# Two sum-and-route stages in another order, and one weight load moved into the stage before it

**Trace summary.** The page is one execution under the profiler, slowest core; times in us unless marked ns, Lnnn a source line. Parts: engine busy times, 40 slices in busy tenths (PEclk is TensorE's granted clock), DMA queues, the critical chain, the costliest instruction groups (busy, mean ns, idle before and its releaser), DMA issues. The chain is left out here.

```text
span 2174.4 us, 46650 instructions
## 1 busy us (share of the span) xinstructions
PE 1962.2 (90%) x16922; PEld 1494.7 (69%) x16922; DVE 1122.8 (52%) x3351; ACT 963.5 (44%) x2533; POOL 606.0 (28%) x917
## 2 busy tenths in 40 slices
PE   6999999988999998799988876988899999959995
PEld 3477777855777777466655655874567777859994
DVE  5388883275888835110025544108578883433333
ACT  2388882145888832111112331214578883211110
POOL 2022221066111115311115343116711111433332
PEclk9999999999999999799999987999989999979997
DMA  3185523000644221423322654631010004131114
GB/s 113 32 233 155 167 84 102 1 10 8 182 119 119 61 79 42 124 98 104 104 83 79 179 166 130 207 109 49 1 43 22 22 12 156 50 123 49 49 45 132
DMA packets 158562, 197.93 MB, mean 91 GB/s; under 512 B 15443, under 2 KB 132142, under 8 KB 158348
## 3 DMA queue, kind: packets, MB, share of 16 engines
q1 hardware_dynamic: 145912, 168.26, 25.4%
q0 software_dynamic: 11616, 26.26, 3.4%
q10 hardware_dynamic: 820, 0.57, 0.1%
HBM read 120.33 MB, written 88.64 MB: 96 GB/s over the span
## 5 line engine op out<-in xcount | busy, mean ns | idle before, releaser
L1052 ACT ACTIVATE att_pr<-all_h,att_nmax 128x512 f32<-128x512 f32 (+3 forms) x768 | 420.1, 550 | 16.8 <-DVE att_nmax L1004 16.8
L1118 PEld LDWEIGHTS att_t_ps<-all_ident,att_pr 64*128 64x128 f32 x3840 | 153.4, 139 | 61.3 <-DVE att_pt L1015 27.7
L2023 PE MATMUL exp_f_h_ps<-exp_f_xs_t,cw_f_w 128*128 128x512 f32 (+1 forms) x512 | 173.4, 499 | 1.5 <-DVE exp_f_xs_t L2061 1.5
L1317 PE MATMUL out_y_ps<-outw_wo,mem_qt 128*128 128x256 f32 x768 | 174.3, 380 | 0.0
L2035 PE MATMUL exp_f_y_ps<-cw_f_w,exp_f_hid 128*128 128x256 f32 x768 | 168.4, 380 | 0.0
L1118 PE MATMUL att_t_ps<-all_ident,att_pr 64*128 64x64 f32 x3840 | 163.9, 225 | 1.2 <-DVE att_pt L1015 0.5
L2091 ACT ACTIVATE exp_f_hid<-exp_f_h_ps 128x512 f32<-128x512 f32 (+1 forms) x128 | 62.4, 490 | 216.8 <-PE exp_f_h_ps L2023 216.8
L2035 PEld LDWEIGHTS exp_f_y_ps<-cw_f_w,exp_f_hid 128*128 128x128 f32 x768 | 145.2, 190 | 19.2 <-issue 0.5
L967 POOL COPY att_rexp<-att_rinv 128x512 f32<-128x512 f32 x96 | 58.6, 610 | 355.6 <-DVE att_rinv L1019 281.7
L1317 PEld LDWEIGHTS out_y_ps<-outw_wo,mem_qt 128*128 128x128 f32 x768 | 144.0, 190 | 19.1 <-issue 0.8
L2244 PEld LDWEIGHTS til_f_ab_ps<-til_f_xs_t,til_f_now 128*128 128x128 f32 x1248 | 148.3, 195 | 5.5 <-DVE til_f_xs_t L2311 3.5
(11 more groups left out here) (404 smaller groups left out, 3927.3 us busy)
## 6 DMA issues: line engine op xcount, KB each, us to landing
sorted_c<-all_zero SPq DMA_DIRECT2D x8, 2056.0 KB, 13.3
sorted_f<-all_zero SPq DMA_DIRECT2D x8, 2056.0 KB, 12.1
cw_f_w<-in_L_ffn_w_dram SPq DMA_DIRECT2D x16, 1024.0 KB, 8.7
cw_f_w<-in_L_ffn_W_dram SPq DMA_DIRECT2D x12, 1024.0 KB, 5.8
band<-rev SPq DMA_DIRECT2D x2, 4096.0 KB, 18.7
tw_f_wab<-in_L_ffn_w_dram SPq DMA_DIRECT2D x2, 4096.0 KB, 20.2
com_f_rows<-expert_f SPq DMA_DIRECT2D x12, 512.0 KB, 6.4
tw_c_xs<-sorted_c SPq DMA_DIRECT2D x39, 128.5 KB, 2.6
```

What stands on the lines that cost most here:

```text
L1052: nc.scalar.activation(pr[u % 4][:, hh, at], sc[u % 4][:, hh, at], ACT.Exp, scale=-1.0, bias=nmax[:, b, q, h:h + 1], accum_out=rsum[:, b, ...
L1118: last = nc.tensor.transpose(t_ps[e % 2][:, half, WIDE * hh + kb, :], pr[u % 4][d, hh, P * kb:P * (kb + 1)], c.ident[d, d])
L1317: nc.tensor.matmul(y_ps[b % 2][:, q, :], c.out_t[:, p, P * at:P * (at + 1)], wo[:, p, :], start=(p == 0), stop=False)
L2023: last = nc.tensor.matmul(h_ps[f % 4][:, 0:cap], w1_sb[n][:, k, P * f:P * (f + 1)], xs_t[n][:, k, :], start=(k == 0), stop=(k == KD - 1))
```

**Timings so far.**

| what | value |
|---|---|
| time, median of 3 runs | 2174.52 us |
| the profiled execution's own time | 2176.12 us |
| its span in the profile | 2174.4 us |
| TensorE matmul busy (PE) | 1962.2 us (90%) |
| TensorE weight load busy (PEld) | 1494.7 us (69%) |
| VectorE busy (DVE) | 1122.8 us (52%) |
| ScalarE busy (ACT) | 963.5 us (44%) |
| GpSimd busy (POOL) | 606.0 us (28%) |
| first sum-and-route stage, 1118 to 1210 us | PE busy 72.42 us, granted clock 0.89 |
| second sum-and-route stage, 1284 to 1350 us | PE busy 36.41 us, granted clock 0.61 |
| attention's last output stage, 1835 to 1921 us | PE busy 65.87 us, granted clock 0.90 |
| start of the last mixture, 1921 to 1945 us | PE busy 17.08 us, granted clock 0.73 |
| the rest of the last mixture, 1945 to 2150 us | PE busy 203.69 us, granted clock 1.00 |

**Computes.**

```python
x = x + _L1_ffn_ref(...)   # "f1": top 2 of 8 experts, a fixed capacity
x = x + _L2_ffn_ref(_L2_cond_ref(x, ...))
#   _L2_cond_ref, "c2": top 2 of 8 experts, no capacity, and a shared expert:
#     p = _leaky(hidden_states @ sw_gate) * (hidden_states @ sw_up) @ sw_down
#     y = (y_sel * topk_w[..., None]).sum(1).reshape(b, s, h) + p
#   _L2_ffn_ref, "f2": top 1 of 8 experts, a fixed capacity
x = x + _L3_ffn_ref(_L3_cond_ref(x, ...))
#   _L3_cond_ref: attention with a relative position bias, a small network of three layers
#   _L3_ffn_ref, "f3": top 2 of 8 experts, no capacity, silu(x @ w1) * (x @ w3) @ w2
```

**Change tried.** First sum-and-route stage: the filler matmuls ahead (`keep_turning`) go from 24 to 12, those between the first transposes and those after the first router product go; the gate product of batch 0 is split in two halves around the rank and router products; in TensorE's queue the router work of batches 2 and 3 changes places with the shared expert's products; in VectorE's queue the sums, the choice of experts, the positions and the shared expert's element-wise work change places, and the tables at the end (`vector_last`) are split into four parts with the shared expert's work between them. Second sum-and-route stage: other places for the first transposes and the first products of the position network on TensorE, and for the network's second layer, its statistics and its normalising on VectorE. Last mixture: its down weights are loaded expert by expert into the half of the attention's output rows that have been projected, once two of the five parts are projected; the rows of the results are later loaded into the other half.

```diff
@@ class Router
     def sync_last(self, sp):
+        if self.down is not None:
+            sp.wait_ge(self.projected, 2)
+            for dst, weight, semaphore in self.down:
+                sp.dma_start(dst, weight).then_inc(semaphore, 16)
         for (semaphore, value), n in zip(self.scattered, self.width):
             sp.wait_ge(semaphore, value + 16 * n * self.mx.top)
...
     def vector_last(self, dve):
+        self.vector_counts(dve)
+        self.vector_owners(dve)
+        self.vector_tables(dve)
+        self.vector_weights(dve)
@@ class TileWeights
+    def place_down(self, by_expert):
+        self.by_expert = True
+        self.wd = by_expert
+        self.loads_d = [(self.wd[:, e, :, :], self.weight_d[e].rearrange("(k p) f -> p k f", p=P), self.wd_loaded) for e in range(E)]
@@ experts_by_tile
                 if t == 0:
-                    pe.wait_ge(tw.wd_loaded, 16)
+                    pe.wait_ge(tw.wd_loaded, 16 * E if tw.by_expert else 16)
@@ class SharedExpert
+    def tensor_half_gate(self, pe, b, f, n):
+        if n == 0:
...
+        for k in range(KD):
+            last = nc.tensor.matmul(self.gate_bank(b, f)[:, n, :], self.wgu[:, k, n, P * f:P * (f + 1)], self.c.xt[:, k, S * b:S * (b + 1)],
+                                    start=(k == 0), stop=(k == KD - 1))
+        if n:
+            last.then_inc(self.gu_ready, 1)
@@ combine_and_share, VectorE
         com.vector(dve, 1)
         part.vector_ahead(dve, 0)
         part.vector(dve, 0)
-        shx.vector_gate(dve, 0, 0)
         com.vector(dve, 2)
         part.vector_ahead(dve, 1)
+        shx.vector_gate(dve, 0, 0)
         part.vector(dve, 1)
         shx.vector_gate(dve, 0, 1)
+        part.vector_ahead(dve, 2)
         com.vector(dve, 3)
-        part.vector_ahead(dve, 2)
+        part.vector(dve, 2)
         shx.vector_gate(dve, 1, 0)
-        part.vector(dve, 2)
+        shx.vector_gate(dve, 1, 1)
         part.vector_ahead(dve, 3)
-        shx.vector_gate(dve, 1, 1)
         part.vector(dve, 3)
+        part.vector_counts(dve)
         shx.vector_gate(dve, 2, 0)
+        part.vector_owners(dve)
         shx.vector_gate(dve, 2, 1)
-        part.vector_last(dve)
+        part.vector_tables(dve)
+        part.vector_weights(dve)
@@ combine_and_share, TensorE
-        keep_turning(nc, c, spare_bank, 24)
-        part.tensor_turn(pe, 0, spare_bank, 2)
+        keep_turning(nc, c, spare_bank, 12)
+        part.tensor_turn(pe, 0)
         keep_turning(nc, c, spare_bank, 4)
         part.tensor(pe, 0)
-        keep_turning(nc, c, spare_bank, 3)
         part.tensor_turn(pe, 1)
-        shx.tensor_gate(pe, 0, 0)
+        shx.tensor_half_gate(pe, 0, 0, 0)
         part.tensor_after(pe, 0)
         part.tensor(pe, 1)
+        shx.tensor_half_gate(pe, 0, 0, 1)
+        part.tensor_turn(pe, 2)
         shx.tensor_gate(pe, 0, 1)
-        part.tensor_turn(pe, 2)
+        part.tensor_after(pe, 1)
         part.tensor(pe, 2)
-        part.tensor_after(pe, 1)
         shx.tensor_out(pe, 0)
+        part.tensor_after(pe, 2)
         shx.tensor_gate(pe, 1, 0)
         part.tensor_turn(pe, 3)
+        shx.tensor_gate(pe, 1, 1)
         part.tensor(pe, 3)
-        part.tensor_after(pe, 2)
-        shx.tensor_gate(pe, 1, 1)
         shx.tensor_out(pe, 1)
         part.tensor_after(pe, 3)
@@ combine_and_relate, VectorE
         com.vector(dve, 3)
+        part.vector_ahead(dve, 2)
         rel.second_hidden(dve)
-        part.vector_ahead(dve, 2)
+        rel.statistics(dve, 1)
         part.vector(dve, 2)
-        rel.statistics(dve, 1)
         part.vector_ahead(dve, 3)
+        rel.normalise(dve, 1)
         part.vector(dve, 3)
-        rel.normalise(dve, 1)
         rel.scale(dve, 1)
@@ combine_and_relate, TensorE
         part.tensor(pe, 0)
-        rel.turn(pe, 0)
         part.tensor_turn(pe, 1)
         part.tensor_after(pe, 0)
         part.tensor(pe, 1)
+        rel.turn(pe, 0)
         part.tensor_turn(pe, 2)
-        rel.product(pe, (0, 1))
         part.tensor_after(pe, 1)
         part.tensor(pe, 2)
+        rel.product(pe, (0, 1))
         rel.product(pe, (2, 3))
@@ build
+            def f3_down():
+                kept3[0].place_down(c.out_t[:, :, 0:T // 2].rearrange("p e (k f) -> p e k f", f=D))
+                return kept3[0].loads_d
+
+            def result_rows(b):
+                return c.out_t[:, 2 * b:2 * b + 2, T // 2:T].rearrange("p k (t d) -> p k t d", d=D)
...
-            experts_by_tile(nc, c, f3, kept3[0], done["f3"], r_f3, com, soon=[kept3[0].load_d])
+            experts_by_tile(nc, c, f3, kept3[0], done["f3"], r_f3, com)
```

More of the change, by code:

```diff
@@ L1189, in attention_output @@
     part = next_part(stack, two_banks[:, 1, :], h_ready, ow)
+    part.projected = y_ready
     iw = inputs() if inputs is not None else None
@@ L1524, in shared, with output_memory @@
     return c
[L1527 to L1530, removed]
+def output_memory(nc, stack, c, l, longer):
+    c.qt = Memory(nc, longer, f"mem{l}q", side="right").sb("qt", [P, HP, T])
     c.out_t = c.qt
+    c.p_null = Memory(nc, stack, f"mem{l}", side="right").sb("p_null", [P, B, QT, H])
 def attention_memory(nc, stack, c, l):
@@ L1643, in __init__ @@
         self.n_iotas = 2 if mx.cap else 5
+        self.down = self.projected = None
         self.linked = 0
@@ L1857, in vector_last, with vector_counts @@
     def vector_last(self, dve):
-        V, mx, r = self.nc.vector, self.mx, self.r
-        n = mx.tiles
+        self.vector_counts(dve)
+        self.vector_owners(dve)
+        self.vector_tables(dve)
+        self.vector_weights(dve)
+    def vector_counts(self, dve):
+        V, mx = self.nc.vector, self.mx
         if not mx.cap:
@@ L1867, in vector_last, with vector_owners @@
             self.link(dve, V.tensor_reduce(self.cum[:], self.cums[:], AX.X, ALU.add))
+    def vector_owners(self, dve):
+        V, mx = self.nc.vector, self.mx
+        n = mx.tiles
+        if not mx.cap:
             self.link(dve, V.tensor_tensor(self.past[:], self.tile_n[:].unsqueeze(2).to_broadcast([P, n, E - 1]),
@@ L1875, in vector_last, with vector_tables @@
             self.link(dve, V.tensor_reduce(self.first[:], self.skipped[:], AX.X, ALU.add))
+    def vector_tables(self, dve):
+        V, mx, r = self.nc.vector, self.mx, self.r
+        if not mx.cap:
             self.link(dve, V.scalar_tensor_tensor(out=self.tile_n[:], in0=self.owner[:], scalar=float(T // P), in1=self.tile_n[:], op0=ALU.mult, op1=ALU.add))
@@ L1881, in vector_last, with vector_weights @@
             dve.wait_ge(self.tabled, 2)
+    def vector_weights(self, dve):
+        V, mx, r = self.nc.vector, self.mx, self.r
         dve.wait_ge(self.exp_ready, 1)
@@ L2107, in __init__ @@
         self.loads = [(self.wab[:, :, n, :], w.rearrange("e (k p) f -> p (e k) f", p=P), self.loaded) for n, w in enumerate(weights[0:2])]
-        self.weight_d = weights[2]
+        self.weight_d, self.by_expert = weights[2], False
     def load_rows(self, sp, t):
@@ L2120, in second @@
         self.xs += [m.sb(f"xs{n}", [P, W]) for n in range(self.early, self.G)]
-        self.wd = m.sb("wd", [P, E * mx.hidden // P, D])
-        self.load_d = (self.wd[:], self.weight_d.rearrange("e (k p) f -> p (e k) f", p=P), self.wd_loaded)
+        if not self.by_expert:
+            self.wd = m.sb("wd", [P, E, mx.hidden // P, D])
+            self.load_d = (self.wd[:].rearrange("p e k f -> p (e k) f"), self.weight_d.rearrange("e (k p) f -> p (e k) f", p=P), self.wd_loaded)
+    def place_down(self, by_expert):
+        self.by_expert = True
+        self.wd = by_expert
+        self.loads_d = [(self.wd[:, e, :, :], self.weight_d[e].rearrange("(k p) f -> p k f", p=P), self.wd_loaded) for e in range(E)]
 def experts_by_tile(nc, c, mx, tw, expert_rows, r, com, ahead=(), soon=(), rel=None):
@@ L2263, in last_product @@
                 for f in range(FC):
-                    last = nc.tensor.matmul(y_ps[t % 2][:], hid_t[t % 2][:, f, :] if small else hid[t % 2][:, P * f:P * (f + 1)], tw.wd[:].rearrange("p (e k) f -> p k e f", k=FC)[:, f, ds(expert, 1), :].rearrange("p a f -> p (a f)"),
+                    last = nc.tensor.matmul(y_ps[t % 2][:], hid_t[t % 2][:, f, :] if small else hid[t % 2][:, P * f:P * (f + 1)], tw.wd[:, ds(expert, 1), f, :].rearrange("p a f -> p (a f)"),
                                             start=(f == 0), stop=(f == FC - 1))
@@ L2365, with __init__ @@
 class Combine:
-    def __init__(self, nc, c, mx, expert_rows, r, start, dst, stack, side=None, spare=None, soon=B, given=None):
+    def __init__(self, nc, c, mx, expert_rows, r, start, dst, stack, side=None, spare=None, soon=B, given=None, pairs=None):
         m = Memory(nc, stack, f"com_{mx.name}", side=side)
@@ L2374, in __init__ @@
         own = 0 if given is not None else mx.top if spare is None else 1
-        rows = [m.sb(f"rows{b}", [P, own, QT, D]) if own else given(b).unsqueeze(1) for b in range(B)]
+        if pairs is not None:
```

(37 more changed lines are left out.)

**Estimate beforehand.** TensorE was taken to bound most of the span; 9 us (first sum stage) - 1 (second) + 7 (last mixture) = 15 us gave 2159 us, 8 times in 10 within 2151 to 2167 us.

**After the run.** Change in run time: -0.59%.

The kernel after took 2161.41 us, the median of four runs (2158.69 to 2164.9); the kernel before, run beside it, 2174.44 us (2173.65 to 2175.08). The ratio is 0.9941, with a 95% interval of 0.9929 to 0.9953: 13 us faster. The forecast was 2159 us.

A forecast was written before the change was run, and what follows sets the result against it.

The forecast's parts named there:

- 9 + 7 - 1 = 15 us: Whole forecast: 9 us gained in the first sum stage, 7 us in the last mixture, 1 us lost in the second sum stage.
- The down weights: Last mixture: loading them during the output stage removes a 4.0 us wait and 2.0 + 1.2 us of slow products, 7.2 us.
- The filler terms: First sum stage, TensorE's queue: halving the filler gains about 3 us, removing a further filler 1 us.
- The two waits: First sum stage: TensorE's waits for VectorE's hidden rows, 2.35 and 2.14 us, filled with router products and gate product; 4.5 us gained.
- the term of 2.7 us: First sum stage: output product after the first wait takes 3.72 us instead of 6.42 at the higher clock; 2.7 us gained.
- The forecast's reserve: First sum stage: 9 us kept of 11, because less filler may leave the clock low for longer.
- brings the statistics forward: Second sum stage: the new order makes the statistics earlier, but GpSimd still takes the third batch's scatters before the root.
- 1 us lost: Second sum stage: the last batch's positions come behind the normalising, so the last scatters start later; 1 us lost.

**Why the prediction was right.**

The main cause of the 13 us is two gains of about 7 us each, less a loss of 3.4 us. The early load of the last mixture's down weights, run alone, made the kernel 7.0 us faster (ratio 0.997, interval 0.9958 to 0.9981) and shortened the stretch from the last mixture's first transposes to the end by 7.3 us. The first sum-and-route stage, changed alone, became 7.0 us shorter (84.15 to 77.12 us), and the kernel 9.0 us faster (ratio 0.9954, 0.9938 to 0.9971). The second sum-and-route stage, changed alone, became 3.3 us longer and the kernel 3.7 us slower (ratio 1.0017, 1.0007 to 1.0026). Forecast were 9 + 7 - 1 = 15 us; the time, 2161.4 us, lies 2.4 us above the forecast of 2159 us. That it came so near is in part luck: in the traces the three stretches come to 11.2 us, 4 us under the forecast's 15, since the first stage gave 7 of its 9 and the second cost 3.4 in place of 1.

**The down weights: right, in size too.** The forecast added the wait of 4.02 us, 2.0 us for the first down product at the lower clock and 1.2 us for the gate product behind it: 7.2 us. (It compared the down product in two views, 3.78 and 1.73 us; in the timeline alone it is 3.78 and 1.89 us, so 1.9 us.) In the trace after, all three are gone (no wait, 1.73 and 3.57 us in the chain of waits) and the stretch is 7.39 us shorter. That the load would cost nothing where it now runs held as well: the stages ahead of the last mixture took 577.7 us with the load alone and 577.5 us before. Here the 4.0 us of wait carried some 3 us of slow work behind it, at a granted clock of 0.50 in the down product and 0.73 in the gate product, and the rows at the two levels gave its size beforehand. That size was not certain: in a run that changed only the first stage's order, the same wait was 3.49 us, the down product took 3.57 us, and the gate product behind it ran at 1.00 in 3.73 us (timeline; 4.99 in the kernel before).

**The first stage: right in direction, one term mis-sized.** In this stage TensorE runs filler matmuls, works through the shared expert's gate and output products, and waits for VectorE's hidden rows ahead of each of the four output products. The forecast summed 3 us of filler ahead, 1 us of a further filler, 4.5 us for the first two of these waits (2.35 and 2.14 us), and 2.7 us for the clock in the first output product, and kept 9 of 11. The filler terms came: with the fillers cut alone the stage became 3.7 us shorter, of 4 us forecast. The two waits went from TensorE's queue, and the later two stayed. The step that failed is the clock: it was taken for a consequence of the 2.35 us wait in front of the slow output product, so that it would go with the wait. With the wait gone that product took 6.50 us (6.42 before) at a granted clock of 0.55 (0.56 before); it now follows a wait of 1.56 us for ScalarE's copy and 16 matmuls of 8 columns, which already ran slow in part (2.50 us in place of 1.95). And the two halves of the first gate product run slower, 6.28 us together against 4.85 us for the undivided product before. So the term of 2.7 us came to nothing, and the clock took more besides: the new order alone, with the old fillers, took 5.2 us of idle time out of TensorE's queue (12.35 to 7.14 us) and gave back 2.0 us in the same 291 matmuls (71.80 to 73.84 us busy), so the stage became 3.2 us shorter, where waits and clock together were forecast at 7.2 us. The forecast's reserve, that fewer fillers may leave the clock low for longer, was right in sign and small: with the fillers cut alone the first gate product took 5.29 us, 0.4 us more.

The Trainium skill, in "TensorE: Matmul & The Clock Gate", section "Part 1: The HAM clock gate", says that the lower clock is the default and that activity of the array releases it, with the two levels 1.2 and 2.4 GHz. The traces agree as far as they go: an output product took 3.72 us at the upper level (granted 1.00), and the first one of the stage 6.3 to 6.7 us in every run, with narrow router products and a wait ahead of it, whichever engine the wait was for.

**The second stage: the loss was seen, but for the wrong reason and at a third of its size.** The position network's normalising on VectorE needs a root from GpSimd, and GpSimd's queue has the third batch's four scatters ahead of that root. The forecast saw this, said that the new order brings the statistics forward, and counted 1 us lost by later scatters of the last batch. Two steps failed. The statistics hardly came forward: they ended 30.2 us behind the stage's first transposes, 30.6 us before, because TensorE's products for them ended at 27.1 us in place of 23.3 us and VectorE waited 3.0 us for these. And the loss isn't that of the last scatters. The new order puts the position network's second layer and its statistics ahead of the third batch's positions in VectorE's queue. The positions came 2.5 us later, and with them the four scatters, and behind these the root (37.1 us into the stage in place of 34.6), although the statistics had ended 6.8 us before it. The last batch's positions, now between the normalising and the scaling, put the scaling off by another 1.0 us. The end of the stage hangs on this chain, not on the last scatters: after the change the scattered rows were fetched at 1334.86 us, when the last row of the position network was stored only at 1337.20 us.

With GpSimd's root moved ahead of the third batch's scatters, and nothing else, the stage with the new order fell from 52.6 to 47.8 us and the kernel from 2178.62 to 2171.6 us, which is faster than before the change (ratio 0.9984, 0.9975 to 0.9994). That shows that the loss passes through the scatters ahead of the root. The root stood behind them before the change too; what the change did was to make them later. TensorE's and VectorE's new orders in this stage were not run apart, so it isn't shown which of the two put them off.

The Trainium skill, in "PSUM — Partial Sum Buffer", section "Engine vs sequencer instructions", says that the queues of ScalarE, VectorE and GpSimd are strictly first in, first out. The trace agrees: the root started 6.8 us after its input was ready, behind scatters that it doesn't depend on.

What stays open is why the clock falls in just these places of the first stage. No run here kept it up through the first output product, and none parts the wait of 1.56 us from the 16 narrow matmuls behind it.

**What to carry to other kernels.**

Moving work earlier in one engine's queue is worth only as much as the next engine's queue lets through: follow the moved result to its consumer and look at what stands ahead of it there, and at what the move has put off on its own engine; here one line in GpSimd's queue decided between 3.7 us lost and 3.3 us won. A load into memory that has been read for the last time hid a start-up wait completely here, and the gain of 7 us was the wait of 4.0 us plus the slow work behind it. Be slow to book a gain from the clock for a removed wait when something else than dense work stands in its place; here a wait of 1.56 us and 16 matmuls of 8 columns did, and the 2.7 us booked came to nothing.

**What the runs showed of the hardware.**

The granted clock was low in the first output product of the first sum-and-route stage whether TensorE had waited 2.35 us directly ahead of it or 1.56 us with 16 narrow matmuls (8 columns) between: 6.42 us at 0.56 before the change and 6.50 us at 0.55 after it, against 3.72 us at 1.00 for others of these products.

A second slow output product of 5.4 us (granted clock 0.67 before and 0.68 after) appears once later in this stage in every trace, behind a wait of 2.1 to 2.2 us. It is the fourth output product before the change, and in the run with the new order and the old fillers; it is the third after the change, and in the run with only the fillers cut, which keeps every order. Other output products behind waits of the same length took 3.72 us. So the length of the wait alone doesn't tell whether the product behind it runs slow; what decides it isn't shown.
